# Relation rows of one tile in four come by gather, the other three by a one-hot product

**Profile.** How to read it: one execution, slowest core, us unless ns; L and a number is a source line. 1 busy time by engine, 2 the same in 40 slices (tenths; PEclk the granted TensorE clock), 3 DMA queues, 4 the chain that set the end, 5 groups by cost and what they waited for, 6 DMA issues and landing times. The chain is left out here.

```text
span 2594.5 us, 49618 instructions
## 1 busy us (share of the span) xinstructions
PE 2131.5 (82%) x14412; PEld 1724.0 (66%) x14412; DVE 1990.0 (77%) x7951; ACT 1308.9 (50%) x3068; POOL 1238.0 (48%) x1401
## 2 busy tenths in 40 slices
PE   3777777599978777599999138886499999999998
PEld 3555555499977777478777126664377777777776
DVE  4999999888867788688887766664577777777774
ACT  1899999733323445466665100000265666566565
POOL 2764444177737775465551007777433333333332
PEclk9999999899988999799999558997699999999999
DMA  3888888577749999444442035664323323333331
GB/s 92 265 254 243 241 242 245 173 211 200 201 139 298 292 298 295 131 135 121 125 126 63 12 81 148 189 190 152 122 86 111 109 100 109 110 104 105 110 102 50
DMA packets 372838, 413.95 MB, mean 160 GB/s; under 512 B 51578, under 2 KB 260366, under 8 KB 372570
## 3 DMA queue, kind: packets, MB, share of 16 engines
q1 hardware_dynamic: 335002, 340.50, 41.9%
q0 software_dynamic: 34496, 69.37, 10.6%
q10 hardware_dynamic: 3072, 0.92, 0.2%
HBM read 264.11 MB, written 179.90 MB: 171 GB/s over the span
## 5 line engine op out<-in xcount | busy, mean ns | idle before, releaser
L1724 PEld LDWEIGHTS p_y<-w,g_T 128*128 128x128 f32 x3136 | 365.4, 192 | 46.4 <-issue 24.2
L1724 PE MATMUL p_y<-w,g_T 128*128 128x128 f32 x3136 | 365.8, 275 | 0.0
L1717 PE MATMUL p_f<-nT,w 128*128 128x512 f32 x784 | 355.1, 596 | 0.0
L1742 ACT ACTIVATE nT<-p_n 128x512 f32<-128x512 f32 x98 | 58.5, 597 | 577.1 <-PE p_n L1732 577.1
L1707 POOL TENSOR_TENSOR rstd<-var,minus_half 128x4 f32<-128x4 f32 x98 | 113.6, 1159 | 450.3 <-ACT res L1755 450.2
L548 POOL DMA_INDIRECT x_dst<-in_x_dram,idx x196 | 193.7, 988 | 228.9 <-DMA edge_x<-x_dst 147.1
L1749 ACT ACTIVATE g_T<-p_f,bf 128x512 f32<-128x512 f32 x392 | 266.8, 681 | 32.2 <-PE p_f L1717 32.1
L1137 POOL DMA_INDIRECT x_src<-x_rows,idx x196 | 185.3, 945 | 163.7 <-DVE normed L1304 73.6
L1542 POOL DMA_INDIRECT x_rows<-xv,idx x196 | 210.7, 1075 | 86.1 <-issue 52.7
L902 POOL DMA_INDIRECT h_src<-h_table,idx x196 | 190.1, 970 | 105.6 <-issue 55.8
L1717 PEld LDWEIGHTS p_f<-nT,w 128*128 128x128 f32 x784 | 142.3, 192 | 142.1 <-issue 142.1
(11 more groups left out here) (303 smaller groups left out, 5746.2 us busy)
## 6 DMA issues: line engine op xcount, KB each, us to landing
xs<-x_rows SPq DMA_DIRECT2D x98, 512.0 KB, 3.6
x_in<-in_x_dram SPq DMA_DIRECT2D x98, 256.0 KB, 4.0
h_table<-h_rows SPq DMA_DIRECT2D x98, 256.0 KB
x_rows<-x_in SPq DMA_DIRECT2D x98, 256.0 KB, 2.7
out_dram<-res SPq DMA_DIRECT2D x98, 256.0 KB, 2.1
x_rows<-x_rows SPq DMA_DIRECT2D x50, 500.0 KB
edge_x<-x_dst SPq DMA_DIRECT2D x98, 128.0 KB, 3.1
h_own<-edge_x SPq DMA_DIRECT2D x49, 256.0 KB, 4.6
```

The costliest lines, as they stand in the source:

```text
L1717: e.matmul(p_f[ch][:], w_1[:, ch * P:(ch + 1) * P], nT[:, g % 2, :], start=True, stop=True).then_inc(f_prod, 1)
L1724: mm = e.matmul(p_y[g % 2][:, a * D:(a + 1) * D], g_T[:, g % 2, ch, a * P:(a + 1) * P], w_2[:, ch, :], start=(ch == 0), stop=(ch == FCH - 1))
```

**Starting point.**

| | before |
|---|---|
| median of 3 runs | 2598.07 us (2591.76 to 2600.58) |
| profiled execution, its own time | 2596.22 us |
| its span | 2594.5 us |
| PE busy | 2131.5 us (82%) |
| PE weight load busy | 1724.0 us (66%) |
| DVE (VectorE) busy | 1990.0 us (77%) |
| ACT (ScalarE) busy | 1308.9 us (50%) |
| Pool busy | 1238.0 us (48%) |
| DMA, mean | 160 GB/s |

**Computes.**

```python
e_h = rel_embed[rel_id]                      # one of 200 rows for each edge
for W_r, W_sl, W_el in [(W_r1, W_sl1, W_el1), (W_r2, W_sl2, W_el2)]:
    self_msg = where(in_deg == 0, h @ W_el, h @ W_sl)
    msg = (e_h + h[src]) @ W_r
    agg = segment_sum(msg, dst)
    h = rrelu(agg * norm + self_msg)         # rrelu(v) = v if v >= 0 else slope * v
x = layernorm(x + h)
```

**Change tried.** The relation rows of the first tile of each group are gathered by Pool from `L0_gnn_rel_embed` in the dense stage, straight into `e_h` (49 gathers). The source rows of that tile go to a buffer of their own, `x_first`, in layer 0. The one-hot comparison, its product and the copy that follows cover the other three tiles; the comparison of a half becomes two instructions (128 and 256 columns), and so does the sum `msg` (128 and 384 columns). EARLY goes from 6 to 16, for the three other tiles of a group (48 gathers of source rows in the dense stage in place of 24). The preparation also turns the relation types into index columns.

```diff
-    EARLY = 6
+    EARLY = 16
@@ prepare
-                    for n, t in enumerate((src_f, dst_in, end_f, seg_f, done_t)):
+                    for n, t in enumerate((src_f, dst_in, end_f, seg_f, done_t, type_f)):
                         to_columns(n, t)
...
+                    e.tensor_copy(type_f[:], type_i[:])
...
-                    for n, t in (..., (3, seg_col[:])):
+                    for n, t in (..., (3, seg_col[:]), (5, idx[:, TYPE_ID, :])):
                         e.tensor_copy(by_half(t), columns(n))
@@ dense, Pool
-                        if m < EARLY * GT:
-                            e.indirect_dma_start(out=x_src[:, m, :], out_offset=None, in_=x,
-                                                 in_offset=bass.IndirectOffsetOnAxis(ap=idx[:, SRC, m:m + 1], axis=0))\
+                        if m < GE:
+                            t = m * GT
+                            e.indirect_dma_start(out=e_h[:, t, :], out_offset=None, in_=L0_gnn_rel_embed,
+                                                 in_offset=bass.IndirectOffsetOnAxis(ap=idx[:, TYPE_ID, t:t + 1], axis=0))\
+                                .then_inc(early_in, 16)
+                        elif m - GE < EARLY * (GT - 1):
+                            t = (m - GE) // (GT - 1) * GT + 1 + (m - GE) % (GT - 1)
+                            e.indirect_dma_start(out=e_h[:, t, :], out_offset=None, in_=x,
+                                                 in_offset=bass.IndirectOffsetOnAxis(ap=idx[:, SRC, t:t + 1], axis=0))\
                                 .then_inc(early_in, 16)
@@ layer 0, Pool
-                        for g in range(EARLY, GE):
-                            k = g - EARLY
-                            if k >= AHEAD:
-                                e.wait_ge(msg_ready, g - AHEAD + 1)
-                            for t in range(g * GT, (g + 1) * GT):
+                        for g in range(GE):
+                            wait(e, msg_ready, g - AHEAD + 1)
+                            t = g * GT
+                            e.indirect_dma_start(out=x_first[:, g % AHEAD, :], out_offset=None, in_=x,
+                                                 in_offset=bass.IndirectOffsetOnAxis(ap=idx[:, SRC, t:t + 1], axis=0))\
+                                .then_inc(gathered[g % AHEAD], 16)
+                            if g < EARLY:
+                                continue
+                            for t in range(g * GT + 1, (g + 1) * GT):
@@ layer 0, TensorE (p_rel)
-                            for j in range(GT):
+                            for j in range(GT - 1):
@@ layer 0, ScalarE (e_h)
-                            e.activation(e_h[:, g * GT:(g + 1) * GT, :].rearrange("p j d -> p (j d)"), p_rel[g % 2][:], ACT.Copy)\
+                            e.activation(e_h[:, g * GT + 1:(g + 1) * GT, :].rearrange("p j d -> p (j d)"), p_rel[g % 2][:, 0:GROUP - P], ACT.Copy)\
@@ layer 0, VectorE (onehot, msg)
-                                ins = e.tensor_scalar(onehot[:, g % 2, half, :].rearrange("p (q i) -> p q i", q=2),
-                                                      rows[:, g % RN, :, 0:W], rel_id[:, half:half + 1], None, ALU.is_equal)
+                                e.tensor_scalar(onehot[:, g % 2, half, 0:P], row_of(g, 1, TYPE), rel_id[:, half:half + 1], None, ALU.is_equal)
+                                ins = e.tensor_scalar(onehot[:, g % 2, half, P:GROUP - P], rows[:, g % RN, 1, 0:W],
+                                                      rel_id[:, half:half + 1], None, ALU.is_equal)
...
-                            e.tensor_tensor(msg[:, g % 2, :, :].rearrange("p j d -> p (j d)"), p_rel[g % 2][:],
-                                            e_h[:, g * GT:(g + 1) * GT, :].rearrange("p j d -> p (j d)"), ALU.add).then_inc(msg_ready, 1)
+                            e.tensor_tensor(msg[:, g % 2, 0, :], x_first[:, g % AHEAD, :], e_h[:, g * GT, :], ALU.add)
+                            e.tensor_tensor(msg[:, g % 2, 1:GT, :].rearrange("p j d -> p (j d)"), p_rel[g % 2][:, 0:GROUP - P],
+                                            e_h[:, g * GT + 1:(g + 1) * GT, :].rearrange("p j d -> p (j d)"), ALU.add).then_inc(msg_ready, 1)
```

More of the change, by code:

```diff
@@ L46, in passed, with used @@
             self.before[k] += 16 * each * len(range(k, items, slots))
+    def used(self, k, dmas):
+        self.before[k] += 16 * dmas
 def wait(eng, sem, value):
@@ L80, in gnn_program @@
     assert P < RELS <= min(2 * P, BYTE)
-    EARLY = 6
+    EARLY = 16
+    assert GE + EARLY * (GT - 1) <= NG
     h1_table = nc.dram_tensor("h1_table", [N + EDGES, D], F32).ap()
@@ L169, in gnn_program @@
         bf2_rows = sb("bf2_rows", [P, D])
-        idx = sb("idx", [P, 5, T], I32)
-        SRC, DST, AT_END, H_SRC, X_SRC = range(5)
+        idx = sb("idx", [P, 6, T], I32)
+        SRC, DST, AT_END, H_SRC, X_SRC, TYPE_ID = range(6)
         rel = sb("rel", [P, 2, D])
@@ L206, in prepare @@
                 src_f = sb("src_f", [Q, W], F32, c)
+                type_f = sb("type_f", [Q, W], F32, c)
                 rel_i = sb("rel_i", [P, 2], I32, c)
@@ L455, in by_half @@
                         return t.rearrange("p (q c) -> p c q", c=2)
-                    e.wait_ge(turned, 5)
-                    for n, t in ((0, idx[:, SRC, :]), (0, src_col[:]), (1, idx[:, DST, :]), (2, idx[:, AT_END, :]), (3, seg_col[:])):
+                    e.wait_ge(turned, 6)
+                    for n, t in ((0, idx[:, SRC, :]), (0, src_col[:]), (1, idx[:, DST, :]), (2, idx[:, AT_END, :]), (3, seg_col[:]),
+                                 (5, idx[:, TYPE_ID, :])):
                         e.tensor_copy(by_half(t), columns(n))
@@ L468, in _, with dense @@
                     e.tensor_copy(att_bias[:], p_att[:, 0:D])
-                    e.wait_ge(turned, 6)
+                    e.wait_ge(turned, 7)
                     e.tensor_copy(by_half(done_col[:]), columns(4))
                     e.tensor_copy(by_half(norm_col[:]), columns(6))
-        def dense(x_src):
+        def dense(e_h):
             XN, PN, SN = 16, 8, 4
@@ L799, in layer @@
                 h_src = sb("h_src", [P, HN, GT, D], F32, c) if l else None
-                onehot = None if l else sb("onehot", [P, 2, 2, GROUP], F32, c)
+                onehot = None if l else sb("onehot", [P, 2, 2, GROUP - P], F32, c)
+                x_first = None if l else sb("x_first", [P, AHEAD, D], F32, c)
                 h_own = sb("h_own", [P, HN, GT, D], F32, c)
@@ L850, in at_step, with rows_gathered @@
                     return 0 <= n - lag < GE
+                def rows_gathered(g):
+                    return sum(1 if h < EARLY else GT for h in range(g % AHEAD, g + 1, AHEAD))
                 def row_of(g, j, kind):
@@ L888, in _ @@
                     if l == 0:
-                        for g in range(EARLY, GE):
-                            k = g - EARLY
-                            if k >= AHEAD:
-                                e.wait_ge(msg_ready, g - AHEAD + 1)
-                            for t in range(g * GT, (g + 1) * GT):
+                        for g in range(GE):
[7 more added lines that the diff above has]
+                            for t in range(g * GT + 1, (g + 1) * GT):
                                 e.indirect_dma_start(out=e_h[:, t, :], out_offset=None, in_=x,
                                                      in_offset=bass.IndirectOffsetOnAxis(ap=idx[:, SRC, t:t + 1], axis=0))\
-                                    .then_inc(gathered[k % AHEAD], 16)
+                                    .then_inc(gathered[g % AHEAD], 16)
                         return
@@ L987, in _ @@
                     if l == 0:
-                        e.wait_ge(early_in, 16 * EARLY * GT)
+                        e.wait_ge(early_in, 16 * (GE + EARLY * (GT - 1)))
                     for n in range(STEPS):
@@ L1005, in _ @@
                             e.wait_ge(rel_prod, g + 1)
-                            if g >= EARLY:
-                                k = g - EARLY
-                                e.wait_ge(gathered[k % AHEAD], gathered.after(k % AHEAD, GT * (k // AHEAD + 1)))
+                            e.wait_ge(gathered[g % AHEAD], gathered.after(g % AHEAD, rows_gathered(g)))
                             wait(e, acc_prod, g - 1)
-                            e.tensor_tensor(msg[:, g % 2, :, :].rearrange("p j d -> p (j d)"), p_rel[g % 2][:],
-                                            e_h[:, g * GT:(g + 1) * GT, :].rearrange("p j d -> p (j d)"), ALU.add).then_inc(msg_ready, 1)
+                            e.tensor_tensor(msg[:, g % 2, 0, :], x_first[:, g % AHEAD, :], e_h[:, g * GT, :], ALU.add)
+                            e.tensor_tensor(msg[:, g % 2, 1:GT, :].rearrange("p j d -> p (j d)"), p_rel[g % 2][:, 0:GROUP - P],
+                                            e_h[:, g * GT + 1:(g + 1) * GT, :].rearrange("p j d -> p (j d)"), ALU.add).then_inc(msg_ready, 1)
                         if at_step(n, A + 4):
@@ L1068, in _ @@
```

(6 more changed lines are left out.)

**Predicted.** TensorE bounds layer 0 before the change, VectorE after it. A gain of 13 to 16 us over 49 groups, against about 1 us for preparation and perhaps another for the first gather: 2586 us predicted, 2576 to 2597 in 8 cases of 10.

**Effect.** Run time went down by 0.65%.

The changed kernel takes 2578.79 us (median of 6 runs, 2578.36 to 2583.5), the kernel before 2595.95 us (median of 6 runs, 2591.76 to 2602.87). The ratio is 0.9935, with a 95% interval of 0.9917 to 0.9952: about 17 us, or 0.65%, faster. The profiled execution of the changed kernel took 2578.36 us, its span is 2576.6 us, 17.9 us less than the span before.

A forecast was written before the change was run, and what follows sets the result against it.

The forecast's parts named there:

- TensorE sets the pace and loses up to 22 us of work: Layer 0: TensorE is always busy; dropping 4 of 16 product instructions saves 0.44 us a group, at most 22 us.
- VectorE takes over as the limit at 4.55 us a group, and leaves 13 to 16 us: Layer 0: VectorE then needs about 4.55 us a group, TensorE 4.43; 49 groups gain 13 to 16 us.
- VectorE's work before: Layer 0: VectorE waits 0.68 us of a 4.9 us group, so its work fills about 4.2 us.
- the work that the change adds to VectorE: Layer 0, each group: two comparison halves cost 0.2 to 0.25 us more, the sum in two parts 0.1 us more.
- a pair at 0.59: Layer 0: comparisons of 128 and 256 columns together take 0.59 us, where one of 512 columns takes 0.51.
- The message sum in two parts: Layer 0: splitting VectorE's sum into two parts costs 0.1 us more a group.
- The preparation and the first gather cost 2 us: The preparation adds about 1 us, and the first gather of layer 0 perhaps another.
- the further gathers of the dense stage: Dense stage: 73 more gathers should be free, since stretches with 73 and 44 got through the same number of instructions.
- Slower, at 2612 us: Gathers delay dense-stage loads and stores 0.15 us a group, 15 us over 98; VectorE takes layer 0's gain; slower: chance 0.08.

The follow-up runs named there:

- the two experiments built on it: The changed kernel with TensorE's fourth product a group put back, ratio 1.0008; the changed kernel with one more tile's product left out from the third group on, ratio 0.9887.

**Why the prediction was right in its time, and where a step was wrong.**

**The main cause.** Layer 0, the first of two layers over the edges, works in 49 groups of four tiles of edges, and TensorE set its pace. The change takes four of TensorE's 44 instructions from each group: the product that fetches one tile's relation rows. TensorE begins 361 instructions in 40 us there before and after, one every 0.111 us, so that is 0.44 us a group, 22 us in 49 groups and 21.3 us in the 48 steps from the first message sum (VectorE's `msg`) to the last. Measured between these two, layer 0 fell from 231.8 to 210.7 us, by 21.1. With the removed product alone put back, and every gather left as changed, it took 231.4 us again and the kernel came to 1.0008 of the time before (0.9996 to 1.002). With only the gathers moved ahead, it came to 1.0005 (0.9991 to 1.0019). The time of 2578.79 us lies inside the forecast of 2576 to 2597, and below the 2586 named as likeliest.

**TensorE sets the pace and loses up to 22 us of work: right.** Before the change TensorE is busy for 40.00 of 40 us, and VectorE waits for it at one place (for the relation product, 24.6 us in 36 groups). The Trainium skill, page "TensorE: Matmul & The Clock Gate", section "Wait — 56ns, not 53.3ns?", has back-to-back matmuls of 128 columns begin every 55.6 ns at 2.4 GHz, and its page "FP8 and Floating Point Precision", section "TensorE Precision Notes", gives true FP32 four passes. By these an f32 product of 128 columns takes an estimated 222 ns. The trace agrees: at a granted clock of 1.00 it records such a product as two instructions, 0.111 us each.

**VectorE takes over as the limit at 4.55 us a group, and leaves 13 to 16 us: wrong.** It needs 4.24 us, shown by the kernel with one more tile's product left out, in which VectorE has no gap and is busy for 40.00 of 40 us. So TensorE, at 40 instructions of 0.111 us or 4.43 us, kept the pace of the changed kernel at 4.45 us, and nearly all of the 22 us arrived.

Two terms were mis-sized. The first is VectorE's work before, taken as 4.2 us: the period of 4.9 less the idle time that the profile shows. That idle time is counted from the end of an instruction, and back to back the next one starts some 0.08 us before that end (0.34 us long, followed after 0.26). By distances between starts (medians in the profile before) the work is 4.05 us: 2.06 for the eight small instructions that make `accT` and `mate`, 0.61 for the sum `msg`, 0.59 for `out_rows`, and 0.40 for each of the two comparisons of 512 columns that make the one-hot.

The second is the work that the change adds to VectorE, taken as 0.3 to 0.35 us; it is 0.19. Each comparison of 512 columns, taken at its duration of 0.51 us, was to become a pair at 0.59. These figures give 0.16 us for the two halves, and not the 0.2 to 0.25 that was put in; with 0.16 VectorE would have come out at 4.46 us, level with TensorE. By starts a pair takes 0.46 us (0.20 and 0.26) in place of 0.40, so the two halves add 0.13. The 0.59 used the 0.26 us after which the instruction that builds `mate` is followed, which does two operations a column; a comparison does one. The message sum in two parts takes 0.20 and 0.47 us where one of 512 columns took 0.61, so that term, put at 0.1 us without a row to show it, is 0.06.

For such sums the Trainium skill, page "Vector Engine (DVE) Microarchitecture Reference", section "5.2 Measured stream behaviour on trn2", gives 1.0417 ns a column and about 75 ns an instruction after overlap. That makes an estimated 0.21 us for 128 columns and 0.48 us for 384; the trace agrees, with 0.20 to 0.21 and 0.47.

That the time still fell inside the range does not speak for this step: the range reached down to a gain of 22 us, which is TensorE's whole share, so the range and not the sum held the measured time. The sum also counted short once more: from 4.9 to 4.55 us is 0.35 us a group or 17 us, and not 13 to 16.

**The preparation and the first gather cost 2 us, and the further gathers of the dense stage (the one before layer 0) nothing: not quite.** Layer 0's first product came 2.8 us later. The first gather of the dense stage, which follows the preparation, came 0.6 us later with the change, 0.5 and 0.9 us later in the two experiments built on it, and 0.3 us later with the preparation left alone. So the preparation took some tenths of a microsecond, where about 1 us was put in. In layer 0 the first message sum followed the first product after 3.9 us instead of 3.8, so the gather issued there was not waited for. The dense stage itself took some 2 us longer. With only more source rows gathered there, and none of the relation rows, its end (layer 0's first product) also came 2.2 us later than before, and it begins 565 TensorE instructions from 180 to 280 us in place of 572. So the further gathers were not wholly free. But the loss is not an even charge on every gather: in the changed kernel the stage's first sum over 512 nodes came 1.6 us later, the 41st of 98 came 3.1 and the last 2.9 us later, though the further gathers went on until 454 us. One profile of each kernel and 2 us are too little to say through what they cost it.

**Slower, at 2612 us, through gathers that hold back the dense stage by 0.15 us a group while VectorE's work takes the gain: did not happen.** That would have been 15 us in the dense stage; it took some 2 us longer, and VectorE's added work fitted into the time that it had been waiting.

**What to carry to other kernels.**

Before work is taken from the engine that sets the pace, add up what the next engine needs by distances between starts of its back-to-back instructions, form by form; a sum of durations, or the period less the idle time, counts the overlapped ends as work. An instruction of another operation is a poor price even at the same width: 128 columns of bytes cost 0.20 us in a comparison and 0.26 us in the instruction that also multiplies. And where two engines lie within 5% of each other (4.43 and 4.24 us here), the next step of the same kind brings only the difference: with a second tile's product left out, a group became 0.21 us shorter and not 0.44.

**What the runs showed of the hardware beyond that.**

Layer 1, which no kernel here changes, took 285.8 us from its first gather to its last `p_acc` product in the profile before and 286.8 after the change, at a DMA share of 0.95 in both. It took 292.2 us with the product put back, 288.8 with only the gathers moved ahead and 292.2 with a second tile's product left out. So a difference between the spans of two profiles holds several us that do not come from layer 0. Whether the spread between runs of one kernel comes from there was not looked into.
